# Cross attention with scores on 32 rows per head group, and values spread by transfers

**Profile.** The page is one execution under the profiler, slowest core; times in us unless marked ns, Lnnn a source line. Parts: engine busy times, 40 slices in busy tenths (PEclk is TensorE's granted clock), DMA queues, the critical chain, the costliest instruction groups (busy, mean ns, idle before and its releaser), DMA issues. The chain is left out here.

```text
span 1197.8 us, 38794 instructions
## 1 busy us (share of the span) xinstructions
PE 973.7 (81%) x13804; PEld 830.2 (69%) x13805; DVE 850.5 (71%) x1875; ACT 635.5 (53%) x2008; POOL 651.2 (54%) x702
## 2 busy tenths in 40 slices
PE   3799999987799999969698589999999744529983
PEld 2677778776688888855498378877887533519872
DVE  6678787777788888865364768878888756375544
ACT  2788888986323322314241378888888521304330
POOL 4888888884211111112474388888888223017773
PEclk9899999999899999987799699999999767559997
DMA  7110111100300000001012511110110000101124
GB/s 231 37 37 21 35 35 35 35 18 3 158 1 1 0 0 0 0 1 36 13 50 70 213 38 39 36 35 25 28 35 19 3 1 0 36 7 47 50 48 131
DMA packets 24375, 48.15 MB, mean 40 GB/s; under 512 B 4656, under 2 KB 16432, under 8 KB 23664
## 3 DMA queue, kind: packets, MB, share of 16 engines
q1 hardware_dynamic: 20336, 39.08, 11.0%
q0 software_dynamic: 3968, 8.13, 2.7%
HBM read 39.99 MB, written 7.21 MB: 39 GB/s over the span
## 5 line engine op out<-in xcount | busy, mean ns | idle before, releaser
L428 ACT ACTIVATE x_probs<-x_sc,x_nmax 128x257 f32<-128x257 f32 x512 | 236.0, 474 | 66.4 <-DVE x_nmax L495 63.8
L572 PE MATMUL x_sc<-x_kt,x_qbd 128*128 128x257 f32 x1024 | 252.1, 390 | 4.1 <-ACT x_probs L428 2.6
L503 DVE STREAM_TRANSPOSE x_probsT<-x_probs 128x512 f32<-128x512 f32 x256 | 179.5, 701 | 83.1 <-ACT x_probs L428 80.0
L572 PEld LDWEIGHTS x_sc<-x_kt,x_qbd 128*128 128x128 f32 x1024 | 179.1, 191 | 38.9 <-ACT x_probs L428 13.9
L495 DVE TENSOR_REDUCE x_nmax<-x_sc 128x2 f32<-128x514 f32 x256 | 164.7, 673 | 22.0 <-PE x_sc L572 21.2
L307 POOL TENSOR_TENSOR x_qbd<-x_qt,consts 128x512 f32<-128x512 f32 x128 | 136.1, 1063 | 43.5 <-DVE x_qt L449 11.4
L408 ACT COPY cross_vb<-x_vs 32x512 f32<-32x512 f32 x192 | 117.3, 611 | 3.2
L591 PE MATMUL x_oacc<-x_probsT,cross_vb 128*32 128x32 f32 x8192 | 98.0, 199 | 11.7 <-DVE x_probsT L503 10.8
L428 ACT ACTIVATION_READ_ACCUMULATOR x_probs<-x_sc,x_nmax 128x1 f32 x512 | 103.8, 203 | 0.0
L558 PE MATMUL x_pj<-cross_ctx_hl,cross_whi 128*128 128x258 f32 x256 | 81.7, 340 | 25.9 <-POOL cross_ctx_hl L204 23.9
L1190 POOL DMA_INDIRECT f_rows<-inbox,source x62 | 62.9, 1014 | 70.2 <-POOLq L926 48.4
(11 more groups left out here) (219 smaller groups left out, 2059.5 us busy)
## 6 DMA issues: line engine op xcount, KB each, us to landing
cross_ctx_raw<-in_ctx SPq DMA_DIRECT2D x64, 258.0 KB, 3.8
w<-in_f_w SPq DMA_DIRECT2D x1, 3456.0 KB, 13.0
w<-in_f_w SPq DMA_DIRECT2D x1, 3072.0 KB, 10.1
inbox<-rows SPq DMA_DIRECT2D x2, 1024.0 KB, 5.1
rows<-f_outbox SPq DMA_DIRECT2D x8, 256.0 KB, 4.3
w<-in_f_w SPq DMA_DIRECT2D x1, 1728.0 KB, 18.7
a_wqkv<-in_a_wqkv SPq DMA_DIRECT2D x1, 1536.0 KB, 8.9
w<-in_f_w SPq DMA_DIRECT2D x1, 1536.0 KB, 13.3
```

Source lines behind the costliest of these rows:

```text
L428: nc.scalar.activation(probs[q][:, j, :], sc[j // 2][:, j % 2, 0:KV], ACT.Exp, bias=nmax[q][:, j:j + 1], accum_out=sums[q][:, j:j + 1]).th ...
L503: nc.vector.transpose(probsT[q][:, 2 * h:2 * h + 2, :], probs[q][:, 2 * h:2 * h + 2, 0:256]).then_inc(s["p_transposed"], 1)
L572: last = nc.tensor.matmul(sc[j // 2][:, j % 2, 0:KV], qbd[p][:, b, G * j:G * (j + 1), :], KT[p][:, b, 0:KV], start=True, stop=True)
```

**Old kernel.**

| what | value |
|---|---|
| median of three runs | 1198.49 us |
| the runs | 1192.74, 1198.49, 1199.49 us |
| span of the profiled execution | 1197.8 us |
| TensorE products busy | 973.7 us (81%) |
| VectorE busy | 850.5 us (71%) |
| GpSimd busy | 651.2 us (54%) |
| ScalarE busy | 635.5 us (53%) |

**Task.**

```python
qh = (q @ Wq + bq).reshape(B, LQ, HEADS, D_K).transpose(0, 2, 1, 3)
kh = (k @ Wk + bk).reshape(B, LKV, HEADS, D_K).transpose(0, 2, 1, 3)
vh = (v @ Wv + bv).reshape(B, LKV, HEADS, D_K).transpose(0, 2, 1, 3)
attn = jax.nn.softmax(jnp.einsum('bhqd,bhkd->bhqk', qh, kh) * scale, axis=-1)
out = jnp.einsum('bhqk,bhkd->bhqd', attn, vh)
return out.transpose(0, 2, 1, 3).reshape(B, LQ, D_MODEL) @ Wo + bo
```

**Patch.** Scores: for each group of four heads, a product contracts over the 32 rows of that group alone, on its own quarter of TensorE's rows. The four products of a batch are issued together, after the last exponential of the batch before. The masked queries shrink by four and are made by one GpSimd instruction for a tile. Keys are projected in fp32 from 64 rows, two batches at once. Values are projected directly in the block layout (the context is stationary, the weights are expanded on the host), copied by ScalarE and spread into `VB` by four transfers for two batches. The 257th key's values come from a further product and are added within the value products. VectorE's order becomes maximum, transpose, maximum, transpose, and the value products run two batches behind the scores.

```diff
-        self.VB = [sb(f"vb{n}", [P, BT * 256 // 32, J, G, DH]) for n in range(2)]
+        self.ctx = [sb(f"ctx{n}", [P, 2, KVP]) for n in range(2)]
+        self.VB = [sb(f"vb{n}", [P, 2, J, DH, KB * 2 * G]) for n in range(2)]
...
+            def spread_values(t, p, m):
+                wait(sp, s["v_spread"], 64 * (2 * t + m))
+                sp.wait_ge(s["v_copied"], 2 * t + m + 1)
+                wait(sp, s["pv_done"], 4 * (t - 2) + 2 * m + 2)
+                for j, r in enumerate(quarter):
+                    sp.dma_start(VB[p][r, m, j].rearrange("p d k -> p (d k)"),
+                                 VS[p][r, m, 0:512]).then_inc(s["v_spread"], 16)
...
+                    qbd[p][:, :, :, :],
+                    QT[:, ds(P * t, P)].rearrange("p (b q) -> p b q", b=BT).unsqueeze(2).broadcast_to([P, BT, J, S]),
+                    con["qmask"].unsqueeze(1).unsqueeze(3).broadcast_to([P, BT, J, S]),
...
+                nc.scalar.activation(KT[p][:, 2 * m:2 * m + 2, 0:KV], pj[:, :, 0:KV], ACT.Identity,
...
+                nc.scalar.copy(VS[p][:, m, :], pj[:, :, :].rearrange("p a n -> p (a n)")[:, 0:768]
...
-                    second_half(n - 1, 1 - b % 2)
                     maximum(n, b % 2, 0)
+                        turn(n - 1, 1 - b % 2, 0)
                     maximum(n, b % 2, 1)
-                    turn(n, b % 2, 0)
+                        turn(n - 1, 1 - b % 2, 1)
+                        inverse(n - 1, 1 - b % 2)
...
+                for h in range(2):
+                    r = slice(CW * h, CW * h + CW)
+                    last = nc.tensor.matmul(pj[:, h, 0:KV], wk[r, :], ctx[p][r, m, 0:KV], start=True, stop=True)
...
+                for k in range(KB):
+                    for j, r in enumerate(quarter):
+                        nc.tensor.matmul(by_dim[r, :, k, :], ctx[p][:, m, 32 * k:32 * k + 32], wv[:, j, :],
+                for j, r in enumerate(quarter):
+                    last = nc.tensor.matmul(pj[r, 1, 0:2 * P], ctx[p][:, m, KV - 1:KV].broadcast_to([P, 32]),
+                                            wvl[:, j, :], start=True, stop=True)
...
-                for j in range(J):
-                    wait(pe, s["exp_done"], 4 * (n - 1) + j + 1)
-                    last = nc.tensor.matmul(sc[j // 2][:, j % 2, 0:KV],
-                                            qbd[p][:, b, G * j:G * (j + 1), :], KT[p][:, b, 0:KV],
+                wait(pe, s["exp_done"], 4 * n)
+                for g in range(G):
+                    last = nc.tensor.matmul(sc[g // 2][:, g % 2, 0:KV], qbd[p][quarter[g], b, :, :],
+                                            KT[p][quarter[g], b, 0:KV], start=True, stop=True)
...
+                for k in range(KB):
+                    for g, r in enumerate(quarter):
+                        nc.tensor.matmul(oacc_v[p][r, cols], 
+                                         VB[p][:, b // 2, :, :, 2 * G * k + G * (b % 2) + g].rearrange("p j d -> p (j d)"),
+                                         probsT[q][:, g, 32 * k:32 * k + 32], start=(k == 0), stop=False)
+                for g, r in enumerate(quarter):
+                    nc.tensor.matmul(oacc_v[p][r, cols], spread[q][:, 0, g, :], con["eye4"], start=False, stop=True)
+                for g, r in enumerate(quarter):
+                    last = nc.tensor.matmul(oacc_rsum[p][r, cols], spread[q][:, 1, g, :], con["eye4"], start=True,
```

More of the change, by code:

```diff
@@ L170, in __init__ @@
     def __init__(self, nc, cx):
[L171 to L174, removed]
-        self.VB = [sb(f"vb{n}", [P, BT * 256 // 32, J, G, DH]) for n in range(2)]
-        self.zero = sb("zero", [P, 1])
+        sb = lambda n, sh: cx.enter_context(nc.sbuf_tensor(f"cross_{n}", sh, F32))
@@ L184, in cross_semaphores @@
     return {n: cx.enter_context(nc.semaphore(f"{name}_{n}")) for n in names}
[L187 to L199, removed]
@@ L202, in split_low, with load_context @@
[L202 to L205, removed]
+def load_context(sp, s, B, W, t, p):
+    wait(sp, s["ctx_loaded"], 16 * t)
+    wait(sp, s["v_mm"], 2 * (t - 1))
+    sp.dma_start(B.ctx[p][:, :, :], W["ctx"][:, bass.ds(2 * t, 2), :]).then_inc(s["ctx_loaded"], 16)
 def cross_start(nc, s, B, W, zeroed=None):
@@ L213, in before @@
         if zeroed:
-            nc.gpsimd.memset(B.zero[:, :], 0.0).then_inc(zeroed, 1)
             for n in range(2):
-                pool.wait_ge(zeroed, n + 1)
                 nc.gpsimd.memset(B.VB[n][:, :, :, :, :], 0.0).then_inc(zeroed, 1)
[L218 to L236, removed]
+            pool.wait_ge(zeroed, 2)
+    return before, None, lambda sp: load_context(sp, s, B, W, 0, 0)
 def cross_attention(nc, cx, norms, name, X, XNT, con, W, s, B):
@@ L251, in cross_attention @@
         ps = lambda n, sh: mem.enter_context(nc.psum_tensor(f"{name}_{n}", sh, F32))
-        wq, wo, bo = (W.get(n) for n in ("wq", "wo", "bo"))
+        wq, wo, wk, wv, wvl, bo = (W.get(n) for n in ("wq", "wo", "wk", "wv", "wvl", "bo"))
         bias = W.get("bias")
-        whi, wlo, ctx_hl, VB, zero = B.whi, B.wlo, B.ctx_hl, B.VB, B.zero
+        ctx, VB = B.ctx, B.VB
         QT = sb("qt", [P, T * P])
-        qbd = [sb(f"qbd{n}", [P, BT, J * G, S]) for n in range(2)]
+        qbd = [sb(f"qbd{n}", [P, BT, J, S]) for n in range(2)]
@@ L257, in cross_attention @@
         KT = [sb(f"kt{n}", [P, BT, KVP]) for n in range(2)]
[L258 to L265, removed]
@@ L266, in cross_attention @@
-        spread = [sb(f"spread{n}", [P, 2, J, G, DH]) for n in range(2)]
-        cc = sb("cc", [P, 3, P])
+        VS = [sb(f"vs{n}", [P, 2, 768]) for n in range(2)]
+        probs = [sb(f"probs{n}", [P, G, KV]) for n in range(2)]
+        probsT = [sb(f"probsT{n}", [P, G, 256]) for n in range(2)]
+        nmax = [sb(f"nmax{n}", [P, G]) for n in range(2)]
+        sums = [sb(f"sums{n}", [P, G]) for n in range(2)]
+        rsum = [sb(f"rsum{n}", [P, G]) for n in range(2)]
+        spread = [sb(f"spread{n}", [P, 2, G, J * DH]) for n in range(2)]
@@ L268, in cross_attention @@
+        rsum_cols = sb("rsum_cols", [P, P])
+        cc = sb("cc", [P, P])
+        bsum = sb("bsum", [P, D])
         table = sb("table", [P, 1])
         sc = [ps(f"sc{n}", [P, 2, 512]) for n in range(2)]
-        pj = [ps(f"pj{n}", [P, 512]) for n in range(2)]
+        pj = ps("pj", [P, 2, 512])
+        by_dim = pj[:, 0, :].rearrange("p (d k c) -> p d k c", d=DH, k=KB)
         oacc = [ps(f"oacc{n}", [P, 512]) for n in range(2)]
-        oacc_v, oacc_last, oacc_rsum, xo = ([o[:, k * P:(k + 1) * P] for o in oacc] for k in range(4))
+        oacc_v, oacc_rsum, xo = ([o[:, k * P:(k + 1) * P] for o in oacc] for k in range(3))
@@ L273, in cross_attention @@
         block = mem.enter_context(nc.Block())
+        quarter = [slice(32 * k, 32 * k + 32) for k in range(4)]
+        q_banks = [sc[0][:, 0, :], sc[0][:, 1, :], sc[1][:, 0, :], sc[1][:, 1, :]]
         def tiles(eng, tile):
@@ L283, in tiles @@
             tile(T - 1, 1, False, True)
+        early = lambda t, n: isinstance(t, int) and t < n
         @block.sync
         def _(sp):
-            load_context(sp, s, B, W, 1)
-            with sp.Fori(2, T) as t:
-                load_context(sp, s, B, W, t)
+            def spread_values(t, p, m):
[5 more added lines that the diff above has]
+                                 VS[p][r, m, 0:512]).then_inc(s["v_spread"], 16)
+            load_context(sp, s, B, W, 1, 1)
+            for t in range(T):
+                spread_values(t, t % 2, 0)
+                spread_values(t, t % 2, 1)
+                if t + 2 < T:
+                    load_context(sp, s, B, W, t + 2, t % 2)
@@ L291, in _ @@
         @block.gpsimd
         def _(pool):
[L293 to L302, removed]
@@ L304, in queries @@
-            def queries(t, p, b):
+            def queries(t, p):
                 wait(pool, s["pair_scored"], 8 * (t - 1))
                 nc.gpsimd.tensor_tensor(
[L308 to L315, removed]
@@ L324, in tile @@
+                    ALU.mult).then_inc(s["qbd_ready"], 1)
+            pool.wait_ge(s["q_ready"], 1)
+            queries(0, 0)
             def tile(t, p, first, last):
-                splits = not (isinstance(t, int) and t + 2 >= T)
                 for b in range(BT):
@@ L328, in tile @@
                     q = b % 2
[L329 to L344, removed]
+                    wait(pool, s["pv_done"], n - 1)
@@ L349, in tile @@
                     pool.wait_ge(s["rsum_ready"], n + 1)
-                    pool.wait_ge(s["spread_ready"], 2 * n + 1)
                     nc.gpsimd.tensor_tensor(
-                        spread[q][:, 1], con["rowmask"].rearrange("p (j g d) -> p j (g d)", j=J, g=G),
-                        rsum[q][:, :].unsqueeze(2).broadcast_to([P, J, G * DH]), ALU.mult).then_inc(s["spread_ready"], 1)
[L354 to L358, removed]
@@ L372, in tile @@
-                    if b == 2 and not last:
-                        if not splits:
-                            pool.wait_ge(s["spread_ready"], 2 * n + 2)
```

(98 more changed lines are left out.)

206 lines of the change are left out of this document (55 added, 151 removed).

**Effect.** Slower: a run takes 7.7% more time than it did.

The changed kernel took 1287.61 us, median of four runs (1283.99 to 1291.7), against 1196.17 us for the kernel before, measured beside it. The ratio is 1.077, with a 95% interval of 1.0735 to 1.0808. The forecast was 1168 us.

A forecast was written before the change was run, and what follows sets the result against it. The prediction took a loop of waits to bound each batch, at 3.72 us instead of 4.0, gaining 0.28 x 128 = 36 us; start and tail add 6: 1198.5 - 36 + 6 = 1168 us, range 1132 to 1212 us.

The forecast's parts named there:

- their 64 records pass in 0.76 us: Value products of a batch, on four column groups: 64 records in 0.76 us, as in the kernel before.
- the transposes at 0.70 us: VectorE's transpose between the two maxima of a batch: 0.70 us of the 3.83 us round.
- loop of waits: Scores 0.70, maximum 0.67, transpose 0.70, maximum 0.67, third exponential 0.47, fourth until next weight load 0.62: 3.83 us a batch.
- steps of the two attentions: Batches in both attentions: 0.28 us gained on each of 128, 36 us in all.
- TensorE's busy time: TensorE's work per batch, summed by durations: about 2.7 us, beside 2.9 us for VectorE.
- allowance for overlap: Back-to-back instructions in a batch's round overlap by some hundredths, estimated to bring 3.83 us to 3.72 us.
- way to the slower side: Row groups do not overlap: first score pair about 1.2 us, loop 4.2, kernel about 1230; slower by over 0.5%: 0.19.
- Start and tail: Projections before the first scores and a longer tail at the end: 3 us more for each attention, 6 in all.

**Why the prediction was wrong.**

The forecast was 1168 us, and the kernel took 1287.6 us against 1196.2. Two costs that the forecast did not have at all made it slower: the stride at which the value weights are read, and the supply of TensorE's instructions. Each is enough by itself. With few instructions and the stride the kernel took 1247.9 us, with all its instructions and neighbouring weights 1256.7 us, with neither 1171.2 us. Both lie in how the new products are issued, not in how much they compute.

**The first cause is the stride of the value weights.** The new layout of the block diagonal values puts the 32 weights that one product loads 256 bytes apart in each partition; before, they were neighbours. The forecast took the value products over as they were ("their 64 records pass in 0.76 us") and the transposes at 0.70 us, and this is the step that failed first. Each weight load took 0.22 us instead of 0.11, and the value products of a batch 1.84 us in the median. That by itself cost little: in two kernels that differ in the stride alone, the next score products start 0.66 us after the fourth exponential with it and 0.62 without. What made it costly is that the other engines slowed too while they ran: the mean transpose went from 0.70 to 0.98 us, the mean exponential from 0.47 to 0.59 us, and GpSimd's masked queries from 1.04 us (with neighbouring weights) to 1.68 us. Of these only the transpose that stands between the two maxima lies in the loop of waits that paces a batch: scores, first maximum, transpose, second maximum, third and fourth exponential, next scores. Between the same two kernels its part of the loop went from 0.63 to 1.13 us, and a batch from 3.86 to 4.41 us. The first two exponentials of a batch went from 0.48 and 0.47 us to 0.80 and 0.54, but the loop runs over the third and fourth, which stayed at 0.48 and 0.47. The two kernels took 1247.9 us and 1171.2 us: 77 us, of which 64 lie in the steps of the two attentions.

The Trainium skill, page "SBUF — State Buffer", section "SBUF: two separate sides", says that TensorE, ScalarE and VectorE's own port pair "never wait on anyone". The trace differs: a transpose took 1.14 us beside strided weight loads and 0.68 us after them, and the same instructions kept 0.70 us beside packed ones; so the measurement decides here. The same page of the Trainium skill says under "Door 1: The DMA port swizzle" that SBUF has lines of 16 bytes and that crossing to a new line has a price. The doubled weight loads agree with its direction; no run here tried other strides.

**The second cause is the supply of TensorE's instructions.** The forecast summed TensorE's busy time (about 2.7 us a batch) and never its instructions: it put their supply at nothing, without a reason. Projecting values straight into block layout, with 32 columns to a product, takes 252 matrix instructions a batch instead of 160 (weight loads and products; an fp32 product is two of each). TensorE's program, a loop of two tiles, was then fetched again at every turn: blocks of 16 KB came throughout (160 on the page, 44 before). At each of the ten turns in the two attentions, every eighth batch, its products stood for 3.2 to 4.2 us. Each time a block began to come 0.3 to 0.5 us after TensorE had stopped, and TensorE went on 1.7 to 1.9 us after the block had landed. After one of these stands the granted clock was 0.50 for some 8 us, where it had been 1.00, and the four score products took 1.24 us instead of 0.72. With fewer instructions a batch (162) and the stride kept, the kernel took 1247.9 us instead of 1287.6: 40 us. Writing out the loop of the changed kernel removed the long steps but gave back 22 us only, as the fetching went on. That a loop grown too long costs by itself is shown on the old code: with four tiles in TensorE's loop instead of two, and the same work, the kernel before took 1208.3 instead of 1196.9 us.

**The two hide one another.** Neighbouring weights alone gave back 31 us of the 77, for a faster loop ran into the supply; writing out the loop beside it brought 1249.0 us. Fewer instructions alone gave back 40 us; with neighbouring weights the same edit was worth 85 us (1256.7 to 1171.2). Only with both causes away did the gain appear, and which is the larger depends on the order in which they are taken away. The kernels with few instructions also project their values with three wide products in place of 36 narrow ones. TensorE's products were not less busy for it (1029 us instead of 983 with the stride, 900 instead of 899 without), but whatever else that changes is in the 40 and the 85 us.

**The loop of waits was right, its length partly by luck.** The forecast put a batch at 3.83 us by whole durations and 3.72 us after an allowance for overlap. With both causes away, the measured step was 3.84 us, almost every time. The overlap is there, and larger than allowed: maximum and transpose start 0.61 and 0.62 us apart, not 0.67 and 0.70. But the four score products hold the first maximum up for 0.84 us and not 0.70, and the two errors cancel.

**Row groups do overlap.** The forecast's way to the slower side was four score products that run one after the other, 1230 us. They passed in 0.72 us together, against 2.07 us for the four over 128 rows. The Trainium skill, page "TensorEngine Tiling (Array Packing)", section "Key Properties", says that tiles work in parallel, and the trace agrees. The kernel was slower for other reasons.

**Start and tail were mis-sized.** The forecast added 3 us for each attention. In the first one the first maximum came at 30.2 us instead of 35.5, and the tail from the last batch's first maximum to the last statistics grew from 6.9 to 9.4 us: together about 3 us less, not 3 more.

**The kernel without either cause comes near the forecast, but not for its reasons.** Its profiled execution was 28 us shorter than the one of the kernel before, and the forecast had 30. The steps of the two attentions bring 17.5 us of that, where the forecast had 36. Some 11 us more lie outside them, where it had 6 us in the other direction: half before the first maximum, half between the two attentions' steps, where the cause is open.

**What to carry to other kernels.**

When a change splits products into smaller tiles, count matrix instructions per turn of the loop as well as busy time, and look at the instruction queue of the page: here 44 blocks meant a loop that stays at hand, 160 one that is fetched again at each turn. A wait for "issue" proves nothing by itself, for the kernel before has some of 0.8 to 1.1 us with no block near; blocks that land shortly before the engine goes on do. Look at the innermost step of every operand that a new layout gives to TensorE, the weights above all: a layout chosen so that transfers can write it in long rows was read at a stride of 256 bytes, and that slowed the other engines as well. A slowed instruction costs only where it lies in the loop that paces the kernel, so split a round into its parts before and after. Two such costs can each look small when removed alone, so remove them together before judging either.

**What the runs showed of the hardware.**

- Weight loads of 32 columns at a stride of 256 bytes took 217 ns each, 110 to 120 ns from neighbouring elements. While they ran, a VectorE transpose took 1.14 us instead of 0.68, and ScalarE's exponential 0.74 instead of 0.47. The maximum, which reads PSUM and writes two numbers, hardly moved in the mean (684 ns against 674 with packed weights).
- TensorE's loop of two tiles stayed at hand with about 1300 matrix instructions, and did not with about 2000 or 2600. Where between them the limit lies was not tried.
- When it is fetched, TensorE's program comes in blocks of 16 KB, and a turn of the loop cost 3.2 to 4.2 us of standing in the changed kernel and 3.3 to 4.2 us in the old one with its loop doubled. TensorE went on 1.7 to 1.9 us after the block had landed.
- Straight code can run dry too. With 252 matrix instructions a batch, the loop written out and neighbouring weights, TensorE stopped within its projections 36 times for over 0.7 us, at most 3.0 us, and went on 1.2 to 1.6 us after a block had landed. With 160 a batch no such long steps arose between the turns.
- After a standing of 4.2 us the four score products took 1.24 us instead of 0.72. The granted clock was 1.00 before the standing and 0.50 (1.2 GHz) from its end for 8 us, which gives 0.69 over a stretch of 11 us.
